# Router logits of the third layer: weights stationary on four column tiles, folded and turned by one 0/1 product per tile

## The chip, the cores and the metric

The program runs on one core of a Trainium2 chip. The metric is the device time of one execution in microseconds; where several runs are given it is their median. TensorE is the matmul engine, with a weight-load queue of its own beside it (PEld in the profile); VectorE, ScalarE and GpSimd (POOL) do the element-wise work, and SyncE (SP) issues most transfers.

## The reference

Four transformer layers over 16 images of 165 tokens (2640 tokens of width 256, fp32 throughout), each with a mixer or attention and a feed-forward part with experts. The change touches the router of the third layer's feed-forward part only:

```python
def _L2_ffn_ref(x, rw1, rb1, rw2, rb2, w1, b1, w2, b2):
    EMB, HID, E, TOPK = (256, 1024, 8, 2)
    logits = jax.nn.silu(jnp.einsum('bsd,dh->bsh', x, rw1) + rb1)
    logits = jnp.einsum('bsh,he->bse', logits, rw2) + rb2
    k_logits, k_index = jax.lax.top_k(logits, TOPK)
    ...
```

The router is a small network of its own: 256 to 1024 with a bias and SiLU, then 1024 to 8 logits with a bias. The two best logits of a token choose its experts.

## The kernel before

The kernel is written by hand in stages, which follow each other (`STAGES`). A stage consists of blocks; in a block each engine has its own program, in order, with semaphores between them, and a barrier of all engines ends each block. No planner reorders anything; the order of the work is the order of the lines.

The third layer's feed-forward part runs `layernorm` (its output transposed lies in `xT`, 128 x 2 x 2640), then `router_mlp`, then `gates` (top two and the tables of the experts' blocks), then `experts`. The router's inputs are asked for in the layer norm's block: SP issues, on one queue, the write of the residual stream to memory (`hd_dram<-h`, L514), and then, in `Inputs.ask` (L127), every load in the order in which `RouterInputs` declares its buffers (L1776): `w` (1024 x 8), `bias`, `w1` (256 x 1024), `b1`; behind them the six loads of the gates (`expert_place` to `spare`). One semaphore counts all loads of the router, and TensorE starts the router only when all of them have landed (`pe.wait_ge(inputs.ready, inputs.total)`).

`router_mlp` (L1786) works on 11 pairs of token tiles, 240 tokens each (`NPAIR` = 11, `PAIR` = 240, `TT` = 120). For a pair g:

- `hidden` on TensorE (L1802): for each of 8 blocks m of 128 hidden features, two matmuls (the two halves of the 256 inputs) with 128x128 weights from `w1` and 240 moving columns, into one of four PSUM banks `ph`. It waits until the bank's content of four blocks before has been read.
- the activation on ScalarE (L1830): SiLU with bias, PSUM to `hid[g % 2]`, one instruction per block. Before a pair it waits until the logits of two pairs before are done (`l_done`), since it overwrites their `hid`.
- `logits` on TensorE (L1810): for each of the two token tiles, 8 matmuls accumulate over the 8 blocks. The activations (128x120) are the stationary operand and the weights (128x8) move, so that the result has tokens on partitions, 8 columns of `pl` per tile.

TensorE issues hidden(0), then hidden(g+1) ahead of logits(g). When all 22 tiles are done, VectorE adds the bias once for all (L1844). Each fp32 matmul leaves two records of a weight load and two of a matmul in the trace.

Elsewhere in the kernel, column tiles are already used by the second layer's attention: `outputs` (L1151) and `sums` (L1161) write `po[32 * j:32 * j + 32, ...]` for j = 0 to 3 in turn, with 32-column weights. The fourth layer's attention has lone products with 32-column weights (L1493, L1497).

Of the kernel before, what the change touches and what calls it, by code (L numbers as in the profile page):

```python
# [25 lines left out]
P = 128  # L26
# [6 lines left out]
TT = 120  # L33
NT = T // TT
PAIR = 2 * TT
NPAIR = NT // 2
# [5 lines left out]
E = 8  # L42
FF = 1024
KF = FF // P
# [15 lines left out]
ds = bass.ds  # L60
# [4 lines left out]
class Core:  # L65
# [5 lines left out]
    def __init__(self, nc, args):  # L71
        self.nc, self.args, self.count, self.live, self.resting = nc, args, 0, [], []
# [62 lines left out]
def columns(ap, parts=P):  # L135

    return ap.rearrange("(k p) n -> p k n", p=parts)


def spread(ap, parts):  # L140

    return ap.rearrange("(a n) -> a n", a=1).broadcast_to([parts, ap.shape[0]])
# [1633 lines left out]
class RouterInputs(Inputs):  # L1776
    def __init__(self, core, room, w1_name, b1_name, w_name, bias_name):
        super().__init__(core, room, "router")
        a = core.args
        self.w = self.buffer("w", [P, KF, E], columns(a[w_name]))  # L1780
        self.bias = self.buffer("bias", [TT, E], spread(a[bias_name], TT))
        self.w1 = self.buffer("w1", [P, KD, FF], columns(a[w1_name]))
        self.b1 = self.buffer("b1", [P, KF], a[b1_name])


def router_mlp(core, name, inputs):  # L1786

    nc, xT = core.nc, core.xT
    w, bias, w1, b1 = inputs.w, inputs.bias, inputs.w1, inputs.b1
    with Room(core, name) as r:  # L1790
        hid = [r.sb(f"hid{s}", [P, KF, PAIR]) for s in range(2)]
        ph = [r.ps(f"ph{i}") for i in range(4)]
        pl = r.ps("pl")
        h_done, h_ready, l_done = core.sems("h_done", "h_ready", "l_done")
        with nc.Block() as block:
            @block.tensor
            def _(pe):
                def hidden(g):
                    for m in range(KF):
                        pe.wait_ge(h_ready, KF * g + m + 1)  # L1800
                        for k in range(KD):
                            last = nc.tensor.matmul(ph[m % 4][:, 0:PAIR], w1[:, k, m * P:(m + 1) * P], xT[:, k, ds(g * PAIR, PAIR)],  # L1802
                                                    start=(k == 0), stop=(k == KD - 1))
                        last.then_inc(h_done, 1)

                def logits(g, s):
                    pe.wait_ge(h_ready, KF * g + KF + 4)
                    for j in range(2):
                        for k in range(KF):
                            last = nc.tensor.matmul(pl[0:TT, ds((2 * g + j) * E, E)], hid[s][:, k, j * TT:(j + 1) * TT], w[:, k, :],  # L1810
                                                    start=(k == 0), stop=(k == KF - 1))
                    last.then_inc(l_done, 1)


                pe.sem_inc(l_done, 2)
                pe.wait_ge(inputs.ready, inputs.total)
                hidden(0)
                with pe.Fori(0, NPAIR // 2) as i:
                    for s in range(2):
                        hidden(2 * i + (s + 1))  # L1820
                        logits(2 * i + s, s)
                logits(NPAIR - 1, 0)

            @block.scalar
            def _(act):
                def hidden(g, s):
                    act.wait_ge(l_done, g + 1)
                    for m in range(KF):
                        act.wait_ge(h_done, KF * g + m + 1)
                        nc.scalar.activation(hid[s][:, m, :], ph[m % 4][:, 0:PAIR], ACT.Silu, bias=b1[:, m:m + 1]).then_inc(h_ready, 1)  # L1830

                act.sem_inc(h_ready, 4)
                act.wait_ge(inputs.ready, inputs.total)

                hidden(0, 0)
                with act.Fori(0, NPAIR // 2) as i:
                    hidden(2 * i + 1, 1)
                    hidden(2 * i + 2, 0)

            @block.vector  # L1840
            def _(dve):
                dve.wait_ge(inputs.ready, inputs.total)
                dve.wait_ge(l_done, NPAIR + 2)
                nc.vector.tensor_tensor(core.lg[:, :, :], pl[0:TT, 0:NT * E].rearrange("p (t e) -> p t e", e=E),  # L1844
                                        bias[:, :].unsqueeze(1).to_broadcast([TT, NT, E]), ALU.add)

# [701 lines left out]
def shape_constants():  # L2548

    c = {"identity": np.eye(P), "counting": np.tile(np.arange(SB), (TT, 1)), "spare_rows": T + np.arange(SB)[:, None],  # L2550
         "row_ids_packed": np.arange(T).reshape(TT, NT), "row_ids_plain": np.arange(T).reshape(NT, TT).T,
          "expert_place": np.tile(E - np.arange(E), (TT, 1))}
    j, k = np.arange(N)[:, None], np.arange(N)[None, :]
    th = np.pi * (2 * k + 1) * j / NF
    co, si = np.cos(th), np.sin(th)
    lo, hi = slice(0, FA), slice(FA, N)
    re, im = co, -si
    dft = [re[:, lo], im[:, lo], np.concatenate([re[:, hi], im[:, hi]], 1)]
    dftc = [re[:, lo], im[:, lo], np.concatenate([re[:, hi], re[:, hi]], 1), np.concatenate([im[:, hi], im[:, hi]], 1)]

    def halves(x):

        y = np.zeros((QP, 2, x.shape[1]))
        y[:Q0, 0], y[:Q1, 1] = x[:Q0], x[Q0:]
        return y

    c["dft"], c["dft_coef"] = halves(np.concatenate(dft, 1)), halves(np.concatenate(dftc, 1))
    ir, ii = co.T / N, -si.T / N
    c["idft"] = np.stack([ir[lo], ii[lo], np.concatenate([ir[hi], ii[hi]]), np.concatenate([ii[hi], -ir[hi]])], 1)
    pos = np.arange(N, dtype=np.float64)[:, None]  # L2570
    c["pos_index"], c["decay"] = halves(pos)[:, :, 0], halves(0.99 ** pos)[:, :, 0]
    f = np.arange(P)
    c["half_mask"] = np.stack([f % 32 // 16 == 1 - x for x in range(2)], 1)
    c["one_row"] = np.stack([f % 32 == 16 * x for x in range(2)], 1)
    c["max_row"] = -c["one_row"].astype(np.float32)
    c["sum_pick"] = np.tile(np.arange(32)[None, None, :] % 4 == np.arange(4)[None, :, None], (Q0, 1, 1))

    ang = (10000.0 ** (np.arange(8) / 8)).astype(np.float32)
    th1 = (np.arange(N, dtype=np.float32)[:, None] * ang[None, :]).astype(np.float64)
    f = np.arange(P)  # L2580
    c["cos1"] = np.cos(th1).T[(f % HD) // 2]
    c["sin1"] = np.sin(th1).T[(f % HD) // 2] * np.where(f % 2, 1.0, -1.0)[:, None]
    inv = (1.0 / 10000.0 ** (np.arange(0, 32, 2) / 32)).astype(np.float32)
    th3 = (np.arange(N, dtype=np.float32)[:, None] * inv[None, :]).astype(np.float64)
    f = np.arange(32)
    c["cos3"] = np.cos(th3).T[f % 16]
    c["sin3"] = np.sin(th3).T[f % 16] * np.where(f < 16, -1.0, 1.0)[:, None]
    c["causal_mask"] = halves(np.where(k > j, -1e30, 0.0))
    c["head_mask"] = np.arange(P)[:, None] // HD == np.arange(P // HD)[None, :]
    c["block_starts"] = np.tile(np.where(np.arange(-(-T // SB)) == 0, -1, SB * np.arange(-(-T // SB))), (TT, 1))  # L2590
    tri = (np.arange(TT)[:, None] <= np.arange(TT)[None, :])
    c["triangle"] = np.stack([tri, np.ones((TT, TT))], 1)
    return {n: np.ascontiguousarray(x, dtype=np.float32) for n, x in c.items()}


def layouts(i):
# [12 lines left out]
        "up": i["L1_ffn_up_weights"].reshape(E * P, D).T, "down": i["L1_ffn_down_weights"].transpose(0, 2, 1).reshape(E * P, D),  # L2609
        "shared_up": i["L1_ffn_shared_up_weight"].T, "shared_down": i["L1_ffn_shared_down_weight"].T,  # L2610
        "ssm_A": i["L2_attn_A"], "ssm_B": i["L2_attn_B"].T, "ssm_C": i["L2_attn_C"].T, "ssm_D": i["L2_attn_D"],
        "rw1": i["L2_ffn_rw1"], "rb1": i["L2_ffn_rb1"], "rw2": i["L2_ffn_rw2"], "rb2": i["L2_ffn_rb2"],
        "W_kv_down": i["L3_attn_W_kv_down"], "W_k_up": i["L3_attn_W_k_up"], "W_v_up": i["L3_attn_W_v_up"],
        "W_q3": i["L3_attn_W_q"], "W_q_rope": i["L3_attn_W_q_rope"], "W_k_rope": i["L3_attn_W_k_rope"],
        "W_q_rope_swap": i["L3_attn_W_q_rope"][:, half], "W_k_rope_swap": i["L3_attn_W_k_rope"][:, half],
# [25 lines left out]
```

## Time and profile before

| | us |
|---|---|
| median of 3 runs | 2991.77 |
| the 3 runs | 2988.54, 2991.77, 3016.36 |
| the profiled execution | 3013.49 |
| its span, first to last instruction | 3011.6 |

| engine | busy us in the span | share |
|---|---|---|
| TensorE (PE) | 2639.7 | 88% |
| weight loads (PEld) | 2167.3 | 72% |
| VectorE (DVE) | 1379.3 | 46% |
| ScalarE (ACT) | 970.2 | 32% |
| GpSimd (POOL) | 539.9 | 18% |

Times in the trace are counted from the first instruction. An engine's busy time is the time in which at least one of its records was open; a matmul's record is longer than its share of the engine, because matmuls are pipelined, so that starts are better compared than durations. A row that merges n instructions gives the start of the first and the time until the last has ended. PEclk is the share of TensorE's full clock that was granted: 1.00 is 2.4 GHz, 0.50 is 1.2 GHz.

### The profile page before, as it was taken

The numbers are of one execution on the slowest core, as the hardware profiler recorded it, in microseconds if no ns is written. First come the engines' busy times: TensorE is split into PE (matmuls) and PEld (weight loads), VectorE is DVE, ScalarE is ACT, GpSimd is POOL, SyncE is SP. The second block draws the span as 40 slices with busy tenths as digits, with TensorE's granted clock in tenths as the row PEclk, the third lists the DMA queues.
The fourth block names the chain that finished last, engine by engine and source line by source line (L and its number), as shares of the span: only waits on it lengthen the run. The fifth ranks groups of instructions, "written<-read, shape, count | busy, mean of one in ns | idle before, by whom it ended". The sixth has DMA issues, their size and how long they took to land. (4 is left out here: it accounts for less than half of the span.)

```text
span 3011.6 us, 57042 instructions
## 1 busy us (share of the span) xinstructions
PE 2639.7 (88%) x18024; PEld 2167.3 (72%) x18025; DVE 1379.3 (46%) x3634; ACT 970.2 (32%) x3003; POOL 539.9 (18%) x438
## 2 busy tenths in 40 slices
PE   5899999769999499998799889699995999997597
PEld 3566667669999366666788669699994677776586
DVE  5544443331111455664566640311113888887411
ACT  2211110214434122332222233134432666663132
POOL 2000002033333122220000000233331211110232
PEclk9999999769999678997799967699997999998598
DMA  5000000254222200000100020533323000001452
GB/s 135 5 0 0 0 0 1 54 175 131 35 37 32 58 1 2 2 2 2 43 0 0 2 54 0 157 93 65 65 35 63 2 0 0 0 0 35 147 161 59
DMA packets 84186, 124.23 MB, mean 41 GB/s; under 512 B 15103, under 2 KB 70286, under 8 KB 83556
## 3 DMA queue, kind: packets, MB, share of 16 engines
q1 hardware_dynamic: 60804, 93.40, 10.6%
q0 software_dynamic: 22640, 29.17, 5.9%
q8 instruction: 62, 1.02, 0.1%
q10 hardware_dynamic: 640, 0.30, 0.1%
q14 instruction: 40, 0.33, 0.0%
HBM read 94.04 MB, written 33.60 MB: 42 GB/s over the span
## 5 line engine op out<-in xcount | busy, mean ns | idle before, releaser
L2272 ACT ACTIVATE ffn_hid<-ffn_ph,ffn_b 128x128 f32<-128x128 f32 x872 | 320.6, 368 | 491.8 <-PE ffn_ph L2252 432.1
L2252 PEld LDWEIGHTS ffn_ph<-ffn_xbT,moe_w 128*128 128x128 f32 x3488 | 411.3, 194 | 10.9 <-issue 5.5
L2252 PE MATMUL ffn_ph<-ffn_xbT,moe_w 128*128 128x128 f32 x3488 | 412.3, 277 | 4.3 <-DVE ffn_xbT L2285 2.7
L2259 PE MATMUL ffn_py<-moe_w,ffn_hid 128*128 128x256 f32 x1744 | 394.5, 379 | 0.0
L2259 PEld LDWEIGHTS ffn_py<-moe_w,ffn_hid 128*128 128x128 f32 x1744 | 322.9, 190 | 39.4
L2221 POOL DMA_INDIRECT hd_dram<-ffn_yb,ffn_put x109 | 173.5, 1592 | 338.3 <-DVE ffn_yb L2297 335.0
L1637 ACT ACTIVATE attn_pr<-attn_sc,attn_nb 82x165 f32<-82x165 f32 (+1 forms) x512 | 198.8, 389 | 22.3 <-PE attn_pt L1551 15.8
L2293 DVE TENSOR_TENSOR ffn_ya<-ffn_py,moe_b 128x256 f32<-128x256 f32 x109 | 46.3, 425 | 329.4 <-PE ffn_py L2259 329.4
L2285 DVE COPY ffn_xbT<-ffn_pt 128x256 f32<-128x256 f32 x112 | 47.6, 425 | 321.5 <-PE ffn_pt L2243 319.6
L1984 POOL TENSOR_TENSOR gates_values<-gates_hot,gates_idv 120x561 f32<-120x561 f32 x12 | 29.9, 2488 | 783.5 <-DVE gates_hot L2106 783.5
L2212 POOL DMA_INDIRECT ffn_xb<-xnd_dram,ffn_take x115 | 119.2, 1037 | 230.3 <-DVE ffn_take L2286 190.6
L1251 ACT ACTIVATE attn_pT<-attn_pt 82x660 f32<-82x660 f32 (+1 forms) x128 | 91.9, 718 | 198.7 <-PE attn_pt L1137 198.7
L1319 DVE TENSOR_REDUCE attn_mz<-attn_ps 83x8 f32<-83x1320 f32 x64 | 97.9, 1530 | 126.1 <-PE attn_ps L1107 124.0
L1540 PE MATMUL attn_ps<-attn_km,attn_qT 128*82 128x495 f32 (+3 forms) x384 | 146.9, 464 | 1.7 <-issue 1.7
L1566 PE MATMUL attn_po<-attn_v,attn_pT 83*82 83x16 f32 (+2 forms) x1536 | 136.9, 221 | 6.9 <-DVE attn_o L1734 6.5
L793 PE MATMUL mix_pf<-mix_v,mixer_fm 82*110 82x384 f32 (+1 forms) x384 | 130.9, 489 | 12.0 <-DVE mix_m L864 12.0
L1613 POOL TENSOR_TENSOR attn_km<-attn_kT,attn3r_hm 128x1320 f32<-128x1320 f32 x32 | 75.9, 2392 | 346.1 <-DVE attn_kT L1687 346.1
L1566 PEld LDWEIGHTS attn_po<-attn_v,attn_pT 83*82 83x82 f32 (+2 forms) x1536 | 130.1, 155 | 10.0 <-DVE attn_o L1734 8.9
L2364 PE MATMUL ffn_ph<-xT,moe_up 128*128 (+1 forms) x528 | 124.3, 372 | 13.1 <-DVEq L2391 13.1
L2374 PE MATMUL ffn_py<-moe_down,ffn_hid 128*120 128x256 f32 x528 | 129.2, 379 | 0.7 <-DVE h L2406 0.7
L1137 PE MATMUL attn_pt<-attn_qp,attn_kp 32*82 32x165 f32 (+1 forms) x1024 | 113.5, 343 | 13.7 <-ACT attn_pT L1251 13.7
L2364 PEld LDWEIGHTS ffn_ph<-xT,moe_up 128*128 128x128 f32 x528 | 102.1, 194 | 23.4 <-issue 13.2
(310 smaller groups left out, 4483.8 us busy)
## 6 DMA issues: line engine op xcount, KB each, us to landing
moe_w<-in_W_dram SPq DMA_DIRECT2D x48, 1024.0 KB, 8.0
hd_dram<-h SPq DMA_DIRECT2D x3, 2640.0 KB, 14.8
xnd_dram<-rows_xn SPq DMA_DIRECT2D x3, 2640.0 KB, 15.2
moe_b<-in_b_dram SPq DMA_DIRECT2D x24, 128.0 KB, 9.0
h<-hd_dram SPq DMA_DIRECT2D x4, 720.0 KB, 7.2
out_dram<-hd_dram SPq DMA_DIRECT2D x1, 2640.0 KB, 10.1
h<-hd_dram SPq DMA_DIRECT2D x4, 600.0 KB, 12.1
ffn_xb<-xnd_dram,ffn_take POOLq DMA_INDIRECT x115, 2.8
```

Of the source, the lines that this page charges most:

```text
L793: last = nc.tensor.matmul(pf[j + c * pair][0:FA, 0:HC], fm[0:m, q, j * FA:(j + 1) * FA], v[0:m, q, c * HC:(c + 1) * HC], start=(q == 0), s ...
L1137: last = nc.tensor.matmul(pt[0:w, j, a * W:(a + 1) * W], kp[rows, b % 3, t, a, k0:k0 + w], qp[rows, b % 3, t, a, f:N], start=not causal, s ...
L1540: nc.tensor.matmul(ps[i % 3][0:m, 0:n * SEEN[q]], qT[s][:, k, t0:t0 + m], km[s][:, k, h0:h0 + n, 0:SEEN[q]], start=True, stop=True).then_i ...
L1566: last = nc.tensor.matmul(po[0:m, f0:f0 + HD], pT[0:w, i % 2, h, kt, 0:m], v[s][0:w, kt, f0:f0 + HD], start=(kt == 0), stop=(kt == KTS[q][ ...
L1637: last = nc.scalar.activation(pr[0:m, i % 2, h, 0:W], src, ACT.Exp, bias=nb[0:m, q, hh:hh + 1], scale=scale, accum_out=sm[0:m, q, hh:hh + 1])
L2212: pool.indirect_dma_start(xb[:, :], None, core.xnd, bass.IndirectOffsetOnAxis(ap=take[:, 0:1], axis=0), bounds_check=T - 1, oob_is_err=Fal ...
L2221: pool.indirect_dma_start(core.hd, bass.IndirectOffsetOnAxis(ap=put[:, 0:1], axis=0), yb[:, :], None, bounds_check=T + SB - 1, compute_op= ...
L2252: last = nc.tensor.matmul(ph[m % 4][:, 0:SB], w1[s][:, k, m * P:(m + 1) * P], xbT[:, k, :], start=(k == 0), stop=(k == KD - 1))
L2259: last = nc.tensor.matmul(py[:, 0:D], hid[:, m, :], w2[s][:, m, :], start=(m == 0), stop=(m == KF - 1))
L2272: nc.scalar.activation(hid[:, m, :], ph[m % 4][:, 0:SB], func, bias=b1[:, ds((WS * i + s) * KF + m, 1)]).then_inc(h_ready, 1)
L2364: last = nc.tensor.matmul(ph[m % 4][:, 0:PAIR], up[:, k, m * P:(m + 1) * P], xT[:, k, ds(g * PAIR, PAIR)], start=(k == 0), stop=(k == KD - 1))
L2374: last = nc.tensor.matmul(py[(2 * e + j) % 3][0:TT, 0:D], hid[s][:, m, j * TT:(j + 1) * TT], down[:, m, :], start=(m == ms[0]), stop=(m == ...
```

## The change

The logits' product is turned round. The weights become the stationary operand: they are padded from 8 to 32 columns with zeros, and block m's 128x32 weights go to column tile j = m % 4, so that PSUM partitions 32j to 32j+31 of `pp` collect the partial logits of blocks j and j+4, with the 240 tokens as columns. VectorE copies that bank to `part` in SBUF. One product per token tile, with `part` (128 x 120) stationary and a 128x8 matrix of zeros and ones moving, adds up the four groups and brings the tokens back to partitions, into the same columns of `pl` as before.

TensorE's order becomes: first half of hidden(g+1), partials(g), second half of hidden(g+1), fold(g). ScalarE waits for `part_done` in place of `l_done`. VectorE has a loop of copies ahead of the final add. The buffers of the router are declared, and so loaded, in the order `w1`, `b1`, `w`, `fold`, `bias`; `fold` is a new input.

```diff
-        self.w = self.buffer("w", [P, KF, E], columns(a[w_name]))
-        self.bias = self.buffer("bias", [TT, E], spread(a[bias_name], TT))
         self.w1 = self.buffer("w1", [P, KD, FF], columns(a[w1_name]))
         self.b1 = self.buffer("b1", [P, KF], a[b1_name])
+        self.w = self.buffer("w", [P, KF, 32], columns(a[w_name]))
+        self.fold = self.buffer("fold", [P, E], a["expert_sum"])
+        self.bias = self.buffer("bias", [TT, E], spread(a[bias_name], TT))
...
-                def hidden(g):
-                    for m in range(KF):
+                def hidden(g, ms):
+                    for m in ms:
...
-                def logits(g, s):
+                def partials(g, s):
+
                     pe.wait_ge(h_ready, KF * g + KF + 4)
+                    for m in range(KF):
+                        j = m % 4
+                        last = nc.tensor.matmul(pp[s][32 * j:32 * j + 32, 0:PAIR], w[:, m, :], hid[s][:, m, :],
+                                                start=(m < 4), stop=(m >= 4))
+                    last.then_inc(part_done, 1)
+
+                def fold(g, s):
+                    pe.wait_ge(part_ready, g + 1)
                     for j in range(2):
-                        for k in range(KF):
-                            last = nc.tensor.matmul(pl[0:TT, ds((2 * g + j) * E, E)], hid[s][:, k, j * TT:(j + 1) * TT], w[:, k, :],
-                                                    start=(k == 0), stop=(k == KF - 1))
-                    last.then_inc(l_done, 1)
-
-
-                pe.sem_inc(l_done, 2)
+                        last = nc.tensor.matmul(pl[0:TT, ds((2 * g + j) * E, E)], part[s][:, j * TT:(j + 1) * TT],
+                                                inputs.fold[:, :], start=True, stop=True)
+                    last.then_inc(folded, 1)
+
+                pe.sem_inc(part_done, 2)
+                pe.sem_inc(folded, 2)
                 pe.wait_ge(inputs.ready, inputs.total)
-                hidden(0)
+                hidden(0, range(KF))
                 with pe.Fori(0, NPAIR // 2) as i:
                     for s in range(2):
-                        hidden(2 * i + (s + 1))
-                        logits(2 * i + s, s)
-                logits(NPAIR - 1, 0)
+                        hidden(2 * i + (s + 1), range(KF // 2))
+                        partials(2 * i + s, s)
+                        hidden(2 * i + (s + 1), range(KF // 2, KF))
+                        fold(2 * i + s, s)
+                partials(NPAIR - 1, 0)
+                fold(NPAIR - 1, 0)
...
-                    act.wait_ge(l_done, g + 1)
+                    act.wait_ge(part_done, g + 1)
...
+                def copy(g, s):
+                    dve.wait_ge(part_done, g + 3)
+                    dve.wait_ge(folded, g + 1)
+                    nc.vector.tensor_copy(part[s][:, :], pp[s][:, 0:PAIR]).then_inc(part_ready, 1)
+
                 dve.wait_ge(inputs.ready, inputs.total)
-                dve.wait_ge(l_done, NPAIR + 2)
+                with dve.Fori(0, NPAIR // 2) as i:
+                    for s in range(2):
+                        copy(2 * i + s, s)
+                copy(NPAIR - 1, 0)
+                dve.wait_ge(folded, NPAIR + 2)
...
+    c["expert_sum"] = np.arange(P)[:, None] % 32 == np.arange(E)[None, :]
...
-        "rw1": i["L2_ffn_rw1"], "rb1": i["L2_ffn_rb1"], "rw2": i["L2_ffn_rw2"], "rb2": i["L2_ffn_rb2"],
+        "rw1": i["L2_ffn_rw1"], "rb1": i["L2_ffn_rb1"], "rw2": np.concatenate([i["L2_ffn_rw2"], np.zeros((FF, 32 - E), np.float32)], 1), "rb2": i["L2_ffn_rb2"],
```

## Rows read from the trace of the kernel before

**Rows 1.** The page, busy time of each engine.

```profile
PE 2639.7 (88%) x18024; PEld 2167.3 (72%) x18025; DVE 1379.3 (46%) x3634; ACT 970.2 (32%) x3003; POOL 539.9 (18%) x438
```

**Rows 2.** Stretch view of the router stage: length, busy us per engine, clock, DMA.

```profile
1774.61:1908.40 133.79, 133.68 (x704) 124.52 (x704) 0.00 (x0) 41.76 (x89) 0.00 (x0) 0.81 0.00 0
```

**Rows 3.** Instruction groups of the router stage, shapes apart: busy us, mean ns, idle before.

```profile
L1802 PE MATMUL router_ph<-xT,mlp_w 128*128 x320 | 83.0, 428 | 0.0
...
L1810 PE MATMUL router_pl<-mlp_w,router_hid 128*120 128x8 f32 x352 | 44.2, 266 | 0.0
```

**Rows 4.** Timeline of TensorE at full clock: start us, us, instructions.

```profile
1840.03 3.43 PE L1810 MATMUL router_pl<-mlp_w,router_hid 128*120 128x8 f32 x32
1843.32 6.73 PE L1802 MATMUL router_ph<-xT,mlp_w 128*128 x32
1849.88 0.28 PE L1810 MATMUL router_pl<-mlp_w,router_hid 128*120 128x8 f32 x2
```

**Rows 5.** Stretch view, TensorE alone: length, busy us, granted clock, DMA.

```profile
1774.61:1780.56 5.95, 5.95 (x15) 0.50 0.01 3
1794.21:1797.62 3.41, 3.41 (x10) 0.50 0.00 0
1835.17:1852.24 17.07, 17.07 (x113) 1.00 0.00 0
1900.03:1908.40 8.37, 8.26 (x42) 0.50 0.00 0
```

**Rows 6.** Timeline, column tiles in the second layer's attention, last at full clock.

```profile
1102.66 2.43 PE L1151 MATMUL attn_po<-attn_pT,attn_v 83*32 83x165 f32 x32
...
1242.62 0.34 PE L1091 MATMUL attn_px<-ident,attn_mz 83*128 83x83 f32 x2 [0.57 <-DVE attn_rr L1271]
1242.88 1.33 PE L1151 MATMUL attn_po<-attn_pT,attn_v 83*32 83x165 f32 x32
1244.15 0.37 PE L1137 MATMUL attn_pt<-attn_qp,attn_kp 32*82 32x165 f32 x2
```

**Rows 7.** Timeline of the fourth layer's attention, lone products with 32-column weights.

```profile
2339.32 1.31 PE L1497 MATMUL attn_pj<-attn_xs,attn3r_wqr 128*32 128x165 f32 x8
2340.57 0.51 PE L1540 MATMUL attn_ps<-attn_km,attn_qT 128*83 128x166 f32 x2
```

**Rows 8.** Timeline at the router's end: TensorE, ScalarE, VectorE.

```profile
1897.64 10.65 PE L1810 MATMUL router_pl<-mlp_w,router_hid 128*120 128x8 f32 x64
1897.84 0.46 ACT L1830 ACTIVATE router_hid<-router_ph,mlp_b 128x240 f32<-128x240 f32 x1 [0.35 <-PE router_ph L1802]
1908.40 0.34 DVE L1844 TENSOR_TENSOR lg<-router_pl,mlp_bias 120x176 f32<-120x176 f32 x1 [140.27 <-PE router_pl L1810]
```

**Rows 9.** Timeline of VectorE, a 128x240 result out of PSUM in `project_skip`.

```profile
1750.42 0.47 DVE L699 SCALAR_TENSOR_TENSOR o_yT<-xT,ssmr_skip,o_py 128x240 f32<-128x240 f32 x1 [0.34 <-PE o_py L671]
```

**Rows 10.** Stretch view of second-layer stages, columns as in rows 2.

```profile
1091.07:1135.44 44.37, 44.02 (x322) 27.77 (x321) 16.29 (x26) 8.48 (x16) 5.63 (x6) 0.50 0.01 1
...
1200.29:1336.83 136.54, 123.59 (x1700) 85.75 (x1698) 90.56 (x166) 44.45 (x80) 39.46 (x42) 1.00 0.01 2
...
1480.20:1702.00 221.80, 218.99 (x1045) 193.60 (x1043) 139.60 (x356) 48.85 (x131) 0.00 (x0) 1.00 0.00 0
```

**Rows 11.** Timeline of SP's queue during the layer norm: issue start, issue us.

```profile
1754.52 0.39 SPq L127 DMA_DIRECT2D mlp_w<-in_rw_dram  x1
...
1765.79 2.11 SPq L127 DMA_DIRECT2D mlp_b<-in_rb_dram  x1
1767.95 0.60 SPq L127 DMA_DIRECT2D rows_place<-in_expert_place_dram  x1
...
1771.03 0.40 SPq L127 DMA_DIRECT2D rows_spare<-in_spare_rows_dram  x1
```

**Rows 12.** DMA issues of 1750 to 1775 us: KB each, us to landing.

```profile
hd_dram<-h SPq DMA_DIRECT2D x1, 2640.0 KB, 14.8
```

**Rows 13.** Waits of the router stage: us in total, times, longest.

```profile
PE router_ph L1802 <- DMA mlp_b<-in_rb_dram: 5.8, 1, 5.8
```

More of the change, by code:

```diff
@@ L1791, in router_mlp @@
         hid = [r.sb(f"hid{s}", [P, KF, PAIR]) for s in range(2)]
+        part = [r.sb(f"part{s}", [P, PAIR]) for s in range(2)]
         ph = [r.ps(f"ph{i}") for i in range(4)]
+        pp = [r.ps(f"pp{s}") for s in range(2)]
         pl = r.ps("pl")
-        h_done, h_ready, l_done = core.sems("h_done", "h_ready", "l_done")
+        h_done, h_ready, part_done, part_ready, folded = core.sems("h_done", "h_ready", "part_done", "part_ready", "folded")
         with nc.Block() as block:
```

## The prediction

> **What bounds the kernel now.** Read the page's engine line first: TensorE is busy for 88% of the span, more than twice as long as VectorE [rows 1]. Stages follow each other behind barriers, so an average says little about one stage. The stretch view does: in the router stage, 1774.61 to 1908.40 us, TensorE is busy 133.68 of 133.79 us, VectorE and the DMAs do nothing, ScalarE is busy for 41.76, and the granted clock is 0.81 [rows 2]. So TensorE alone sets this stage's length, and what is taken off it there moves everything behind it forward.
>
> Inside the stage there are two products. Each matmul leaves two records: 11 pairs x 8 blocks x 2 halves of the contraction x 2 = 352 for the hidden product, and 11 x 2 x 8 x 2 = 352 for the logits [rows 3]; the first row lacks 32 whose form is listed apart. The timeline at full clock, start to start, gives their prices: 32 logits records take 1843.32 - 1840.03 = 3.29 us, 0.103 us each, though only 8 columns move: the price is that of the 128x120 weights. 32 hidden records with 240 moving columns take 1849.88 - 1843.32 = 6.56 us, 0.205 us each [rows 4]. 11 x (6.56 + 3.29) = 108.4 us; and 133.79 x 0.81 [rows 2] = 108.4 us too. So the stage is 72.2 us of hidden product, 36.2 us of logits, and 25.4 us that half clock costs.
>
> Where does the clock fall? It is 0.50 at the start, rises at 1780.56 during dense hidden work, stands at 0.50 again after a logits burst (1794.21 to 1797.62) and for the last 8.37 us, where two logits bursts follow each other; but from 1835.17 to 1852.24 it stays 1.00 although a whole burst lies inside [rows 4, 5]. Full clock is 2.4 GHz, half 1.2. TensorE was never idle: what preceded each fall was the logits' weight loads with 8 columns behind each.
>
> **Removed.** 32 logits records per pair, 36.2 us at full clock.
>
> **Added on TensorE: the partial products.** 8 matmuls, 16 records per pair, 128x32 weights, 240 moving columns, four neighbours on four column tiles. Nearly the same form exists in the first attention (second layer): 83x32 and 82x32 weights, four column tiles in turn, 165 columns. At full clock 32 records take from 1242.88 to 1244.15, 1.27 us [rows 6]. One at a time at the pace of [rows 4] they would take 32 x 0.205 x 165/240 = 4.5 us; four at once 1.13 us. So they do run four at a time, with some 0.14 us at the end; and two records of 83 columns ahead of the burst take 0.26 us instead of 0.14 us, so going in costs about 0.12 us. For 240 columns: 16 x 0.205 / 4 = 0.82, plus 0.14 and 0.12, is 1.08 us per pair. The upper bound is records that run one after the other, as the lone 128x32 products of the second attention (fourth layer) do, 8 of them in 1.25 us [rows 7]: 16 x 0.205 + 0.26 = 3.54 us. I take 1.08, since the bursts of [rows 6] take the tiles in the same order.
>
> The Trainium skill (TensorEngine Tiling (Array Packing), Key Properties) says that a change of tiling mode drains TensorE; the trace agrees, with the 0.12 and 0.14 us above, and they are in the sum. The same engine's page (TensorE: Matmul & The Clock Gate, Measured speedup vs the span model) gives 2.38 times for three column tiles, 79% of ideal; by that the partials would be an estimated 1.04 + 0.26 us and the gain 2.4 us less. The trace has 89% with both ends in it, so the row decides.
>
> **The fold.** 2 matmuls, 4 records, 128x120 weights and 8 columns: the logits' own form, 4 x 0.103 = 0.41 us [rows 4]. Per pair 1.08 + 0.41 = 1.49 against 3.29.
>
> **What must be covered.** Partials(g) wait for the last activation of pair g. Four blocks of hidden(g+1) lie ahead, 3.28 us; the last activation ends 0.66 us after the hidden product has given way to the next records (1897.84 + 0.46 against 1897.64) [rows 8]. Queued behind that wait is the other half of the hidden product, and nothing else late. VectorE's copy of 128x240 from PSUM costs 0.47 us plus 0.34 us until it starts [rows 9]; it has the second half of hidden, 3.28 us, before the fold asks for it, and VectorE was idle. ScalarE needs 0.46 us per block against TensorE's 0.82 [rows 4, 8] and waits for nothing new: its wait for the partials of two pairs back ends during the preceding hidden product. All nil. If the cover were gone, the cost would be that 0.8 us copy, 9 us over 11 pairs.
>
> The last pair has no cover: the activation's end (0.66 - 0.41 of the fold before it = 0.25), after the partials 0.34 + 0.47 for the copy, and some 0.4 us for the fold's and the final add's hand-overs: 1.5 us.
>
> **The clock.** After the change no weight-load stretch lasts over 0.41 us, and the partials keep all four tiles streaming; between them lie 3.28 us of dense work. I take it that the clock rises as before during the first hidden product, which is unchanged and is followed by four more blocks, and stays. The start costs 5.95 / 2 = 3.0 us [rows 5]. For it: in the first attention, whose TensorE work holds such tile bursts throughout, 136.54 us passed at 1.00; in the second layer's experts (the hidden and output products with 219 of 221.8 us busy) likewise [rows 10].
>
> **The loads.** w1 moves ahead of w, w grows from 32-byte to 128-byte pieces (96 KB more), a fold input is added. All are issued by SP on one queue behind the 2640 KB write of the stream [rows 11, 12], and TensorE started 5.8 us late on the last of them [rows 13]; w was issued at 1754.52, b1 at 1765.79 for 2.11 us, the last input of the stage behind at 1771.03, so SP itself had about 3 us to spare, and one more issue does not bind it. The new 128x8 input looks like the expert_place load, 0.60 us; b1, also 32 bytes per partition, took 2.11 [rows 11]. Bounds: -2.1 (the reorder takes waiting off the queue) to +2.1; I take +0.6. ScalarE's queue and POOL's have no part in it.
>
> **Sum.** 72.2 + 11 x 1.49 = 88.6; start 3.0, tail 1.5: 93.1 us, against 133.8: 40.7 less, with the loads 40.1. The profiled execution took 3013.49 us (span 3011.6), so it would take 2973. It lies 21.7 us above the median of the runs, 2991.77, and nothing ties that to this stage, so I forecast **2952 us**, 1.3% less.
>
> **Rivals.**
> A, tiles don't overlap. The partials cost 3.54 us: 2.46 x 11 = 27.1 us more, 13.0 gained, 2979. For it: lone 32-wide products do run one by one [rows 7]. Against: [rows 6].
> B, the clock keeps falling as now, since partials and fold together still interrupt the dense work: (88.6 + 1.5) / 0.81 = 111.2 us, 22 gained with the loads, 2970. For: one burst of 3.29 us was enough for it. Against: one such burst also passed without a fall, and the new ones are a third as long.
> C, slower: the clock is not kept up at all. In the first attention 44.37 us passed at 0.50 with TensorE busy for 44.02 [rows 10]; column-tile bursts took 2.43 instead of 1.33 us there [rows 6]. If it did so through the router, 2 x 88.6 + 1.5 = 178.7 us, 45.5 more, 3037. It decides once the clock is at half for over 65% of the stage: 88.6 / (1 - 0.65/2) + 2.1 = 133.4. Against: every fall in this stage ended within the next hidden product. The Trainium skill (TensorE: Matmul & The Clock Gate, What's actually happening) lets the clock follow how busy the engine has recently been; the 44 us above, at 99% busy and half clock, do not agree, which is why C has a chance.
> That the change does not do what it says would be a copy or fold that waits: 9 us less gained, within the range.
>
> **Chances.** Forecast 0.76, B 0.12, A 0.07, C 0.05. Three runs of before spread from 2988.54 to 3016.36, so 1% (30 us) is what can be told from nothing, and a gain of 40 can be measured as less: of the forecast's 0.76 I give 0.70 to faster. B and A are within 1% and take the other 0.06: 0.25. Slower 0.05. Range: forecast less a few us where the clock of later stages falls well, up past B and A: 2934 to 2982.
>
> **What will show it.** The router stage near 93 us at a granted clock of 0.97; partials' 16 records start within about 1 us; fold's four within 0.45; VectorE's copies done while hidden runs, no idle of TensorE over 0.1 us before partials or fold except in the last pair; first matmul of the stage 5 to 8 us after the layer norm's last. A partial burst near 3.5 us is A; clock 0.8 is B; 0.5 is C; a wait before the stage above 7.9 us makes the loads the missed term.

## The result and the profile after

| | before | after |
|---|---|---|
| median of 4 runs each, us | 3000.61 | 2949.05 |
| lowest to highest, us | 2988.54 to 3016.36 | 2946.78 to 2977.65 |
| profiled execution, us | 3013.49 | 2950.02 |
| its span, us | 3011.6 | 2948.2 |

The ratio worked out from the single runs is 0.9863, with a 95% interval from 0.9817 to 0.9910: faster by 1.4%, or about 41 us. The forecast was 2952 us and 1.3%. The two medians of this table lie further apart, 51.6 us, because the median of before moved from 2991.77 to 3000.61 us with its fourth run; 26 more runs of the kernel before, made beside the experiments in sets of 19 and 7, have medians of 2988.1 and 2989.0 us, 39 and 40 us above 2949.05.

The two profiled executions lie 63.5 us apart, which is more than the change is worth. So the first reading is where the 63.5 us sit. The router stage, from its first hidden matmul to the final add, starts at 1754.6 instead of 1774.6 us and takes 91.4 instead of 133.8 us [rows 2]; behind it 1102.2 us remain to the last instruction, against 1103.2. That is 20.0 + 42.4 + 1.0. Only the 42.4 us are the changed stage; the 20.0 us lie ahead of it, in a stage that the change doesn't touch, and are taken up at the end.

The stretch view of after, columns as in [rows 2]: the start at half clock, the rest, and the stage as a whole:

```profile
1754.61:1758.28 3.67, 3.66 (x9) 3.17 (x10) 0.00 (x0) 1.60 (x2) 0.00 (x0) 0.50 0.03 5
1758.28:1845.98 87.70, 86.88 (x564) 73.61 (x563) 4.50 (x12) 40.08 (x88) 0.00 (x0) 1.00 0.00 0
1754.61:1845.98 91.37, 90.54 (x572) 76.78 (x572) 4.50 (x12) 41.67 (x89) 0.00 (x0) 0.98 0.00 0
```

The clock rises once and then stays at 2.4 GHz to the end of the stage; before, it fell again and again [rows 5]. TensorE is still busy for all but 0.8 us: it remains what bounds the stage, with less to do. VectorE's 4.5 us are its 11 copies, 0.41 us each.

One pair of the changed kernel, timeline of TensorE and VectorE (start us, us, engine, instructions):

```profile
1766.32 1.02 PE L1814 MATMUL router_pp<-router_hid,mlp_w 128*32 128x240 f32 x16
...
1767.26 3.51 PE L1805 MATMUL router_ph<-xT,mlp_w 128*128 x16
1767.49 0.41 DVE L1859 COPY router_part<-router_pp 128x240 f32<-128x240 f32 x1 [20.26 <-PE router_pp L1814]
...
1770.61 0.49 PE L1821 MATMUL router_pl<-mlp_fold,router_part 128*120 128x8 f32 x4
...
1770.95 3.49 PE L1805 MATMUL router_ph<-xT,mlp_w 128*128 x16
...
1774.37 1.02 PE L1814 MATMUL router_pp<-router_hid,mlp_w 128*32 128x240 f32 x16
```

From one burst of partials to the next, 1766.32 to 1774.37, a pair takes 8.05 us; before it took 3.29 + 6.56 = 9.85 us at the same clock [rows 4]. Read the starts: the 16 records of the partials take 0.94 us, half of the hidden product 3.35, the fold 0.34, and the other half 3.42. The copy ends at 1767.90, 2.7 us before the fold needs it: it is covered.

The last pair has no cover, and there the chain is in the open:

```profile
1843.79 1.02 PE L1814 MATMUL router_pp<-router_hid,mlp_w 128*32 128x240 f32 x16 [0.23 <-ACT router_hid L1844]
1844.87 0.41 DVE L1859 COPY router_part<-router_pp 128x240 f32<-128x240 f32 x1 [4.51 <-PE router_pp L1814]
...
1845.33 0.58 PE L1821 MATMUL router_pl<-mlp_fold,router_part 128*120 128x8 f32 x4 [0.53 <-DVE router_part L1859]
1845.96 0.34 DVE L1867 TENSOR_TENSOR lg<-router_pl,mlp_bias 120x176 f32<-120x176 f32 x1 [0.68 <-PE router_pl L1821]
```

Each bracket names what ended the wait: ScalarE's last activation, the partials, the copy, the fold.

### The profile page after: what moved, and what is told of

Read it like the earlier page. It is cut to its first block and busy times, and to the rows that moved or that the text cites. A ratio compares the mean times of both kernels' runs of the same rounds, so it can differ in the third digit from the quotient of the medians.

```text
span 2948.2 us, 56824 instructions
## 1 busy us (share of the span) xinstructions
PE 2574.8 (87%) x17892; PEld 2106.8 (71%) x17893; DVE 1383.1 (47%) x3645; ACT 969.3 (33%) x3003; POOL 539.0 (18%) x438
## 5 line engine op out<-in xcount | busy, mean ns | idle before, releaser
L1137 PE MATMUL attn_pt<-attn_qp,attn_kp 32*82 32x165 f32 (+1 forms) x1024 | 107.0, 328 | 13.8 <-ACT attn_pT L1251 13.8
L803 PEld LDWEIGHTS mix_pi<-mixer_gm,mix_y 110*128 110x128 f32 x768 | 111.2, 189 | 10.5 <-issue 5.1
```

The lines of the kernel that those rows point to most:

```text
L803: last = nc.tensor.matmul(pi[c % 2][:, 0:N], y[:, j, c * P:(c + 1) * P], gm[:, j, :], start=(j == 0), stop=(j == 3))
```

## The experiments

All are read by the length of the router stage in their profile, as above, because the rest of the program varies by some 20 us from run to run for a reason of its own (last section). There is one profile of each kernel, so a stage's length is one measurement; where whole-kernel times are given they say how far they bear it out. Theory 1 is the prediction's: the records' prices, and a clock that stays up.

### How much of the gain is the clock? (old_split)

The kernel before, with the logits' 32 records of a pair in two bursts instead of one:

```diff
-                        hidden(2 * i + (s + 1))
-                        logits(2 * i + s, s)
+                        hidden(2 * i + (s + 1), range(KF // 2))
+                        logits(2 * i + s, s, (0,))
+                        hidden(2 * i + (s + 1), range(KF // 2, KF))
+                        logits(2 * i + s, s, (1,))
...
```

> The logits product of before, unchanged, but its 32 records per pair are issued as two bursts of 16 (one token tile each), one between the halves of the next pair's hidden product and one behind it. TensorE's work is the same as before: 108.4 us at full clock. Theory 1 (the clock fell because 3.3 us of weight loads with 8 moving columns came in one piece): the granted clock of the router stage rises from 0.81 to about 0.97, and the stage from first hidden matmul to the final add takes 108.4 + 2 to 3 for the start at half clock + up to 3 for its last pairs = 111 to 115 us, some 20 less than 133.8. Theory 2 (the share of such records, 33% of the time at full clock, decides, in pieces or not): clock about 0.81, stage 130 to 136 us. Under theory 1 about half of the 42 us that the changed stage saved came from the clock alone.

Measured: the stage took 111.1 us, and the whole kernel 0.9953 of before (0.9922 to 0.9985). Stretch view, TensorE alone (length, busy, clock, DMA), and timeline:

```profile
1756.32:1867.45 111.13, 111.02 (x704) 0.98 0.00 0
...
1789.69 3.49 PE L1802 MATMUL router_ph<-xT,mlp_w 128*128 x16
1793.02 1.75 PE L1810 MATMUL router_pl<-mlp_w,router_hid 128*120 128x8 f32 x16
1794.62 3.49 PE L1802 MATMUL router_ph<-xT,mlp_w 128*128 x16
1797.94 1.75 PE L1810 MATMUL router_pl<-mlp_w,router_hid 128*120 128x8 f32 x16
...
1861.99 5.35 PE L1810 MATMUL router_pl<-mlp_w,router_hid 128*120 128x8 f32 x48
```

All 704 records are there as before, at the same prices (16 logits records 1.60 us, 16 hidden 3.32), yet the granted clock is 0.98 instead of 0.81 and the stage is 22.7 us shorter. So theory 1 holds and theory 2 falls: what brought the clock down was that the weight loads came 3.3 us in one piece, and not their share of the work. Not every such piece did: the one at 1840.03 [rows 4, 5] and another at 1887.79 were passed at full clock. The last line shows the only long piece that old_split has left, the 48 logits records at its end; 4.7 us after it starts, at 1866.7, the clock falls to 1.2 GHz, for the first time since the stage's start. Cutting the bursts in two also halves the hidden work that stands between two of them, and the two were not told apart.

By these profiles the changed kernel's 42.4 us split into 22.7 from breaking up the logits and 19.8 from the cheaper form. The size of the first is less sure than its sign: the whole kernels' medians lie 14.6 us apart (2988.14 and 2973.53), and the interval reaches from 4 to 23 us.

### Do the four tiles run together? (one_tile)

```diff
-                        j = m % 4
-                        last = nc.tensor.matmul(pp[s][32 * j:32 * j + 32, 0:PAIR], w[:, m, :], hid[s][:, m, :],
-                                                start=(m < 4), stop=(m >= 4))
+                        last = nc.tensor.matmul(pp[s][0:32, 0:PAIR], w[:, m, :], hid[s][:, m, :],
+                                                start=(m == 0), stop=(m == KF - 1))
...
```

> The changed kernel with all eight partial products of a pair on the one column tile 0 (eight accumulating matmuls; copy and fold use its 32 partitions alone). Theory 1 (four tiles run at a time, 0.205 us / 4 per record): 16 records one after the other cost 3.28 instead of 0.82 us, 2.46 more per pair, 27 more over 11: the stage 91.4 + 27 = 118 us, and from the start of the partials to the next hidden record 3.4 us instead of 0.94. Rival (the tiles do not overlap, the gain is that of swapping which operand is stationary): the stage stays at 91 to 93 us. What the clock does with a lone 32-column stream of 3.3 us is open: if it falls as it did after the logits bursts, up to 25 us more, 143.

Measured: stage 121.1 us, whole kernel 0.9985 (0.9964 to 1.0006).

```profile
1800.12 3.43 PE L1813 MATMUL router_pp<-router_hid,mlp_w 128*32 128x240 f32 x16
1803.48 3.51 PE L1805 MATMUL router_ph<-xT,mlp_w 128*128 x16
1806.91 0.58 PE L1820 MATMUL router_pl<-mlp_fold,router_part 32*120 32x8 f32 x4
1807.42 3.51 PE L1805 MATMUL router_ph<-xT,mlp_w 128*128 x16
...
1776.89:1898.01 121.12, 120.55 (x572) 0.98 0.00 0
```

The same 16 records now take 1803.48 - 1800.12 = 3.36 us instead of 0.94: the rival falls, the four tiles do run together. At full clock, swapping the operands alone gains nothing over the logits' 3.29 us; the tiles are the gain. The stage is 3 us longer than expected: 0.17 us per pair since the fold with 32 rows takes 0.51 instead of 0.34, and 0.8 us because the clock rose later at the start. The open point came out well: 3.4 us of a lone 32-column stream did not bring the clock down, though 3.3 us of weight loads with 8 columns had. So this stage is 12.7 us shorter than before's, although partials and fold take 3.36 + 0.51 us per pair at full clock where the logits took 3.29.

### What is a record, and what is a visit? (partials_twice, two_bursts)

```diff
-                    for m in range(KF):
+                    for m in list(range(KF)) * 2:
```

> The changed kernel with each burst of partials done twice over in one piece (32 records, the second time overwriting the first). It measures the streaming price alone, with no further switch of tile mode: theory 1 says 16 x 0.205 / 4 = 0.82 us per pair, 9.0 over 11, stage 100.4 us. Rival (a record has a floor of its own, of 0.07 us or more, as the 1.2-clock bursts of the attention showed): 1.1 us or more per pair, stage 103.5 or more.

Measured: 101.1 us, 9.8 more than the changed kernel's 91.4, of which 0.9 is a later rise of the clock at the start. The 32 records, the hidden product behind them, and the stage:

```profile
1782.31 1.83 PE L1814 MATMUL router_pp<-router_hid,mlp_w 128*32 128x240 f32 x32
1784.06 3.51 PE L1805 MATMUL router_ph<-xT,mlp_w 128*128 x16
...
1760.86:1861.99 101.13, 100.34 (x748) 0.97 0.00 0
```

1.75 us for 32 against 0.94 for 16: the second 16 cost 0.81 us, 0.051 each. Theory 1 said 0.82; the rival's floor of 0.07 us does not exist at full clock. Its ground was a misreading: 0.07 us is what streaming costs at half clock, 2 x 1.13 us for the attention's 32 records.

The second kernel visits the tiles once more per pair:

```diff
-                        hidden(2 * i + (s + 1), range(KF // 2))
-                        partials(2 * i + s, s)
-                        hidden(2 * i + (s + 1), range(KF // 2, KF))
+                        hidden(2 * i + (s + 1), range(2))
+                        partials(2 * i + s, s, range(4))
+                        hidden(2 * i + (s + 1), range(2, 4))
+                        partials(2 * i + s, s, range(4, 8))
+                        hidden(2 * i + (s + 1), range(4, KF))
```

> The changed kernel with each pair's partials in two bursts of four matmuls (8 records each), after blocks 1 and 3 of the next hidden product. Same work, one more visit to the tiles per pair. Theory 1 (a visit costs 0.12 us in and 0.14 us out beside the streaming): 10 pairs x 0.26 = 2.6 us more than 91.3 plus what the start at half clock happens to add (0 to 1.5): 94 to 95.5 us. Rival (the gap is the fill of the first column tiles and hides): under 92.5.

Measured: 94.9 us, 3.6 more, 0.3 of it at the start: 0.33 us for each extra visit.

```profile
1755.90:1850.84 94.94, 94.15 (x572) 0.98 0.00 0
```

That is inside the expected 94 to 95.5, with a visit somewhat dearer than 0.26 us. What of it is the change of tile mode, and what is the weight loads on either side of a visit, was not told apart.

### Was the copy covered by the order? (uncovered)

```diff
-                        hidden(2 * i + (s + 1), range(KF // 2))
+                        hidden(2 * i + (s + 1), range(KF))
                         partials(2 * i + s, s)
-                        hidden(2 * i + (s + 1), range(KF // 2, KF))
                         fold(2 * i + s, s)
```

> The changed kernel with the hidden product of the next pair whole, and partials and fold one behind the other after it, as the logits of before were placed. Theory 1 (the order hides VectorE's copy): TensorE waits for the copy in each pair, from the end of the partials to the fold about 1.0 us as in the last pair of the changed kernel (partials 1843.79, fold 1845.33, less 0.94 for the partials: 0.6), so 10 pairs x 0.6 to 1.0 = 6 to 10 us: stage 97 to 101 us. Rival (the copy hides anyway behind TensorE's queue, or the interleaving itself costs two clean switches): 90 to 92 us. The clock stays above 0.95 under both.

Measured: 101.3 us at a clock of 0.97, just above the expected 97 to 101, 9.9 more, 0.7 of it at the start: 9.2 us, or 0.9 us for each of the 10 pairs that had been covered. One pair, and the fold's line over the whole stage (busy us, mean ns, idle before):

```profile
1803.91 1.02 PE L1814 MATMUL router_pp<-router_hid,mlp_w 128*32 128x240 f32 x16
...
1805.08 0.41 DVE L1858 COPY router_part<-router_pp 128x240 f32<-128x240 f32 x1 [8.42 <-PE router_pp L1814]
...
1805.64 0.65 PE L1821 MATMUL router_pl<-mlp_fold,router_part 128*120 128x8 f32 x4 [0.72 <-DVE router_part L1858]
...
L1821 PE MATMUL router_pl<-mlp_fold,router_part 128*120 128x8 f32 x44 | 6.6, 258 | 7.7 <-DVE router_part L1858 7.7
```

TensorE now idles before each fold, 7.7 us in all, 0.5 of it before the last one, as in the changed kernel. The waits are thus 7.2 us more than in the changed kernel; the other 2.0 us were not traced to a cause. The prediction priced the lost cover at 9 us; it is 9.2. A change without the interleaved order would have gained a fifth less.

### What did the loads do? (old_load_order, loads_first)

This is the prediction's weakest term. From the end of the layer norm's last copy to the first hidden matmul, 5.56 us passed after the change (1749.05 to 1754.61) against 4.67 before: 0.9 more where 0.6 was put. But SP's queue shows something that was not foreseen. After the change:

```profile
1736.12 2.49 SPq L127 DMA_DIRECT2D mlp_w<-in_rw_dram  x1
1738.65 9.62 SPq L127 DMA_DIRECT2D mlp_fold<-in_expert_sum_dram  x1
1748.31 0.55 SPq L127 DMA_DIRECT2D mlp_bias<-in_rb_dram  x1
...
1753.33 0.40 SPq L127 DMA_DIRECT2D rows_spare<-in_spare_rows_dram  x1
```

One tiny issue takes 9.62 us, and SP ends its block at 1753.73, only 0.9 us before the router starts at 1754.61; before, there were 3.2 us [rows 11]. In the waits of after, TensorE waits last for ScalarE's first instruction in the router's block (ACTq L1846), that is, for the block to begin, and its weights' queue for the last of the router's loads:

```profile
PEld router_ph L1805 <- DMA mlp_bias<-in_rb_dram: 7.0, 1, 7.0
PE router_ph L1805 <- ACTq L1846: 6.7, 1, 6.7
```

Putting the declarations back in the order w, fold, bias, w1, b1:

```diff
-        self.w1 = self.buffer("w1", [P, KD, FF], columns(a[w1_name]))
-        self.b1 = self.buffer("b1", [P, KF], a[b1_name])
         self.w = self.buffer("w", [P, KF, 32], columns(a[w_name]))
         self.fold = self.buffer("fold", [P, E], a["expert_sum"])
         self.bias = self.buffer("bias", [TT, E], spread(a[bias_name], TT))
+        self.w1 = self.buffer("w1", [P, KD, FF], columns(a[w1_name]))
+        self.b1 = self.buffer("b1", [P, KF], a[b1_name])
```

> The changed kernel with the router's loads in the order of before: w, fold, bias, w1, b1. The stage itself must stay at 91 to 94 us. Read: from the layer norm's last copy (ScalarE) to the first hidden matmul, 4.67 us before and 5.58 after the change, and from the same copy to SP's last issue, 1.49 and 4.69. Theory 1 (the order decides what SP's queue is blocked on, w's 1024 small pieces stop the issues behind them): SP ends 1.5 to 2.5 us after the copy again, start after 4.7 to 5.5 us. Rival (the extra input and the larger w decide, whatever the order): 4.7 and 5.6 as in the changed kernel.

Measured: stage 91.4 us; SP ends 1.15 us after the last copy, and the router starts 3.47 us after it, earlier than in any kernel with the write ahead of the loads (old_split, with before's own loads, 4.24) and than either theory said. The rival, that the order doesn't matter, falls.

```profile
1740.13 0.39 SPq L127 DMA_DIRECT2D mlp_w<-in_rw_dram  x1
1740.57 6.49 SPq L127 DMA_DIRECT2D mlp_fold<-in_expert_sum_dram  x1
1747.10 4.26 SPq L127 DMA_DIRECT2D mlp_bias<-in_rb_dram  x1
...
1756.30 0.40 SPq L127 DMA_DIRECT2D rows_spare<-in_spare_rows_dram  x1
```

So the wider w and the extra input cost nothing, and the new order, with w1 and b1 ahead of w, cost 2.1 us. The load of w, with its 1024 pieces, was issued in 0.39 us as first in line, and the issue behind it took 6.49 us; placed third, it took 2.49 us, and the issue behind it 9.62. Which part of the new order does it was not told apart. The profiles of the other experiments repeat the comparison: in the five kernels with the new order and the write ahead of the loads, the router starts 5.1 to 5.6 us after the last copy, and 0.9 us after SP's last issue each time; in the three with w first it starts 3.5 to 4.7 us after the copy, and 2.3 to 3.3 us after SP. So with the new order it is SP's part of the layer norm's block that ends last and holds the router back.

The next kernel, loads_first, keeps the changed kernel's order of loads and lets every layer norm ask for its inputs ahead of the large write:

```diff
-                if rows is not None:
-                    sp.dma_start(rows.stream[:, :, :], h[:, :, :]).then_inc(rows.stream_out, 16)
                 for i in inputs:
                     i.ask(sp)
+                if rows is not None:
+                    sp.dma_start(rows.stream[:, :, :], h[:, :, :]).then_inc(rows.stream_out, 16)
```

> The changed kernel with SP's issues of every layer norm's block in another order: the inputs first, the 2640 KB write of the stream to memory behind them (three stages have that write; the router's is one). Theory 1 (inputs land late only because they queue behind the write): in the router's layer norm the first matmul comes 1.5 to 2.5 us after the last copy instead of 5.58, 3 to 4 us less; in the two stages whose logits are made inside the layer norm TensorE waits 53.8 / 2 = 26.9 us in all for the last input, and most of it goes, 20 to 26 us; in all 23 to 30 us less than the changed kernel. Rival (the write then runs into the gates' loads and the first expert blocks, which gives the time back): gates' stages longer by what the layer norms lose, total within 8 us of the changed kernel.

Measured: 2926.16 us median of 4 runs (2917.79 to 2956.27), 0.9793 of before (0.9714 to 0.9873), some 23 us less than the changed kernel by the two medians, which were measured apart and whose intervals against before overlap. So the stages must show it. The eleven input loads are issued in 5.7 us and the write follows; the router starts 0.80 us after the last copy, sooner than the expected 1.5 to 2.5.

```profile
1726.26 0.58 SPq L127 DMA_DIRECT2D mlp_fold<-in_expert_sum_dram  x1
1726.88 0.45 SPq L127 DMA_DIRECT2D mlp_bias<-in_rb_dram  x1
...
1730.10 0.40 SPq L127 DMA_DIRECT2D rows_spare<-in_spare_rows_dram  x1
1730.54 0.43 SPq L516 DMA_DIRECT2D hd_dram<-h  x1
```

The wait for the last input in the two other stages (us in total, times, longest), in the changed kernel and then here:

```profile
PE rows_logits L561 <- DMA rows_spare<-in_spare_rows_dram: 26.5, 2, 13.9
```

```profile
PE rows_logits L561 <- DMA rows_spare<-in_spare_rows_dram: 2.3, 2, 1.4
```

24.2 us there and 4.8 us at the router are 29 us. The spans differ by 26.9 us (2948.2 and 2921.3), with 2.1 us against it from the attention in the last section. Next to nothing was given back: theory 1 holds, the rival falls. By its median this is the fastest kernel of the study.

## Why the prediction was right

Step by step, in the prediction's order.

- **TensorE alone bounds the stage, and what is taken off moves all behind it.** So it did: 42.4 us in the stage, 1.0 us behind it.
- **Partials 1.08 us per pair.** 0.94 start to start, and the hidden half ahead of them takes 3.42 where 3.28 was counted: 1.08 together. The streaming of 16 records was put at 0.82 us and measured at 0.81. The visit was put at 0.26 and measured at 0.33 in two_bursts. Rival A's price, 3.54, was 3.36 start to start when it was run, 3.5 with what the hidden half ahead takes longer.
- **Fold 0.41.** 0.34 start to start, and the hidden half ahead of it takes 3.35 where 3.28 was counted: 0.41 together. The pair's 6.56 + 1.49 = 8.05 us was measured as 8.05.
- **Cover.** The copy is hidden; without the cover it costs 9.2 us against the 9 named, 0.9 us for each of 10 pairs where 0.8 for each of 11 was put.
- **Clock.** Rose in the first hidden product and stayed, 0.98 against 0.97. The start cost 3.67 / 2 = 1.8 us where 3.0 was put; it was 3.5 to 5.5 us long in the kernels run beside 5.95 before, so that it came out 1.2 us better is luck. Rivals B and C did not come. That the fall had to do with the one-piece bursts was argued in the prediction and is now shown by old_split. C's ground, 44 us at half clock with TensorE busy, is real, but came in the attention alone, in three of the nine profiles.
- **Tail 1.5.** The fold of pair 9 starts at 1843.07 and the add at 1845.96, 2.89 us; less 1.08 and twice 0.41 this leaves 1.0.
- **Loads +0.6.** Measured +0.9, inside the bounds. Here a step failed: "one more issue does not bind it", and with it the sense of the bounds, where the reorder was named as the end that gains. The reorder cost about 2.1 us and used up SP's slack: of the 3.2 us between its last issue and the router, the 0.9 that are left in all five kernels with the new order and the write ahead are the hand-over from one block to the next, so that some 2.3 us could be used and not 3. w's width and the fold input, for which +0.6 was put, cost nothing. The sum hid it, since the two errors went against each other.

Sum: 93.1 forecast, 91.4 measured; the 1.7 us are the start and the tail. For the whole kernel 40.1 us were forecast and 41 measured, with an interval of 27 to 55. The prediction's choice to subtract from the median and not from the profiled execution mattered more than any term: the sum against 3013.49 gave 2973. It was well founded, as the last section shows, but that 2949.05 came within 3 us of 2952 is luck too, with runs of one kernel that spread by 28 and 31 us.

## What to carry to other kernels

Where a few moving columns follow wide weight loads, look at the granted clock of that stretch before anything else: here 22.7 of 42.4 us by the profiles, 15 of 41 by the whole kernels, were to be had by cutting the burst in two, with no instruction changed. A narrow product is cheap on column tiles only if neighbours go to different tiles (0.94 against 3.36 us), and the extra hop through PSUM costs nothing only while other matmuls stand between (9.2 us if not). And read the queue of loads ahead of a stage: moving the large write behind the inputs' loads, in three stages, was worth about half as much as the change.

## What the runs showed that was not expected

**The 20 us ahead of the change.** The second layer's attention runs the same instructions in every kernel here, but one of its lines, from its first to its last record, takes 326.7 us in the profile of before and 303.6 after:

```profile
L1161 PE MATMUL attn_po<-attn_pT,attn1r_pick x1024: 301/305/482, 1082.2 to 1408.9; 83*32 83x165 f32 x86, 82*32 82x165 f32 x85
```

```profile
L1161 PE MATMUL attn_po<-attn_pT,attn1r_pick x1024: 301/305/483, 1083.3 to 1386.9; 83*32 83x165 f32 x86, 82*32 82x165 f32 x85
```

Over this line's time, before is at 1.2 GHz in four stretches, 89 us together: 44.37 us with TensorE busy for 44.02 [rows 10], two of 10 us, and the last 24.5 us. After is there only once, for the last 35 us, where TensorE is busy for 88%:

```profile
1048.40:1352.00 303.60, 272.09 (x3662) 186.89 (x3662) 201.27 (x355) 99.47 (x180) 84.29 (x90) 1.00 0.01 2
1352.10:1387.00 34.90, 30.63 (x330) 20.02 (x330) 5.73 (x13) 6.58 (x10) 0.00 (x0) 0.50 0.00 1
```

Half clock costs at most half of its length, 45 and 17 us; the difference, 27 us, is enough for the 23.1 us. The stages between this line and the router took 2.0 us longer after (0.9 of them at the loads), and the line began 1.1 us later, which leaves the 20.0 us.

The other profiles fall on either side: 303.7, 305.7, 308.2 twice and 312.8 us, and 326.5 and 326.7. The three long ones are the three with the 44 us stretch. So a stage whose own instructions are untouched differs by some 20 us from one execution to the next through its clock, which is about the spread of the runs. What decides it stayed open; it was not tried. One_tile, whose stage is 12.7 us shorter than before's, came out as 0.9985 only, 2 us by the medians, and old_split too gained 8 us less than its stage. This spread may be the reason, or a stage of before that loses less to the clock in other executions than in the one profiled; neither was shown.

**The clock did not follow how busy TensorE was.** The Trainium skill (TensorE: Matmul & The Clock Gate, What's actually happening) says that the clock is granted by how busy the engine has recently been. By busy time as the profile counts it, the router's trace does not bear that out: TensorE was busy for 111.0 of 111.1 us in old_split and 133.7 of 133.8 before, and the clock was 0.98 and 0.81. What differed was how long weight loads with 8 moving columns went on in one piece, 1.6 or 3.3 us; a 3.4 us stream of 240 columns on one tile kept full clock.
